# The key and value weight of the second cross attention gets its own place and comes first

## What was changed

The key and value piece moves ahead of the query pieces in the stream. It no longer takes a rotating slot: ScalarE and GpSimd write it to W2, which lies in the memory of the attention's first output chunks once the last chunk has been split (dve_o1 "lo" 15). The queries go to a tensor Q2 beside it. The rounding of the first query piece (now o1+9) stands ahead of the row tiles, that of the second (o1+10) stays at the last tile. TensorE computes keys, then values, then queries.

```diff
-    kinds += [("q2", i) for i in range(2)] + [("kv2", 0)] + [("o2", i) for i in range(2)]
+    kinds += [("kv2", 0)] + [("q2", i) for i in range(2)] + [("o2", i) for i in range(2)]
...
-WHOLE = ("kq", "qx")
+WHOLE = ("kq", "qx", "kv2")
...
+        Q2 = at("Q2", [128, NB, 4, S], F, rQO)
+        W2 = at("W2", [128, 2, PW], R, rQO + 14336)
...
             for c in range(12):
                 o_hi(e, "o1", c + 4)
-                if c % 2:
+                if c % 2 and c < 11:
                     round_w(e, o1 + c // 2 + 3)
...
+            k = piece["kv2", 0][0]
+            e.wait_ge(*upon("dve_o1", "lo", 15))
+            e.wait_ge(*upon(f"sp_stg{k % NSTG}", k))
+            e.activation(W2[:, 0, :], stg[k % NSTG][:, :], ACT.Copy).then_inc(*done("act_kv2"))
+            round_w(e, o1 + 9)
             for t in range(NT):
                 if t == NT - 1:
-                    round_w(e, o1 + 9)
                     round_w(e, o1 + 10)
                 ln_root(e, "ln2", t)
...
         def pool_o1(e):
             o1 = piece["o1", 0][0]
-            for k in range(o1 + 3, o1 + 11):
+            for k in range(o1 + 3, o1 + 8):
+                rest_w(e, k)
+            k = piece["kv2", 0][0]
+            e.wait_ge(*upon("act_kv2"))
+            e.tensor_tensor(W2[:, 1, :], stg[k % NSTG][:, :], W2[:, 0, :].bitcast(F), A.subtract).then_inc(*done("pool_kv2"))
+            freed[k] = ("pool_kv2",)
+            for k in range(o1 + 9, o1 + 11):
                 rest_w(e, k)
...
-        K_BANK, Q_BANK = (7, 0, 1, 2), (3, 7, 0, 1)
+        K_BANK, Q_BANK = (7, 0, 1, 2), (7, 0, 1, 2)
 
         def pe_q2(e):
-            has_w(e, piece["kv2", 0][0])
+            e.wait_ge(*upon("pool_kv2"))
             e.wait_ge(*upon("dve_o1", "kc"))
             for c in range(4):
                 if c:
                     e.wait_ge(*upon("dve_ln", "ln2", K_BANK[c], "lo"))
                 key2(e, c, 0, K_BANK[c])
-            e.wait_ge(*upon("dve_ln", "ln2", 3, "lo"))
+            for b in range(2):
+                e.wait_ge(*upon("dve_ln", "ln2", 3 + b, "lo"))
+                value2(e, b, 3 + b)
             for u in range(4):
-                if u:
-                    e.wait_ge(*upon("act_q2", "k", u - 1))
+                e.wait_ge(*upon("act_q2", "k", u))
                 query2(e, u, Q_BANK[u])
-                if u == 1:
+                if u == 0:
                     ln_turn(e, "ln2", NT - 1, xn[0], NT - 1)
-            e.wait_ge(*upon("act_q2", "k", 3))
-            value2(e, 0, 2)
-            e.wait_ge(*upon("dve_ln", "ln2", 4, "lo"))
-            value2(e, 1, 4)
```

More of the change, by code:

```diff
@@ L1833, in query2_out @@
             e.wait_ge(*upon("pe_q2", "q", u))
-            e.activation(q_at(half, 0, 2 * i + e_), psv(bank), ACT.Copy).then_inc(*done("act_q2", u))
+            e.activation(Q2[:, 4 * half:4 * half + 4, 2 * i + e_, :], psv(bank), ACT.Copy).then_inc(*done("act_q2", u))
         def key2(e, c, half, bank):
-            w = slot(piece["kv2", 0][0])
-            mm3(e, PS[:, bank, 0:HT], w[:, 0, c * 128:(c + 1) * 128], w[:, 1, c * 128:(c + 1) * 128],
+            mm3(e, PS[:, bank, 0:HT], W2[:, 0, c * 128:(c + 1) * 128], W2[:, 1, c * 128:(c + 1) * 128],
                 KC[:, 0, 4 * half:4 * half + 4, :], KC[:, 1, 4 * half:4 * half + 4, :], True, True).then_inc(*done("pe_q2", "k", c, half))
         def value2(e, b, bank):
-            k = piece["kv2", 0][0]
-            w = slot(k)
-            mm3(e, PS[0:S, bank, :], KC[:, 0, b, :], KC[:, 1, b, :], w[:, 0, 512:1024], w[:, 1, 512:1024], True,
+            mm3(e, PS[0:S, bank, :], KC[:, 0, b, :], KC[:, 1, b, :], W2[:, 0, 512:1024], W2[:, 1, 512:1024], True,
                 True).then_inc(*done("pe_q2", "v", b))
-            if b == NB - 1:
-                freed[k] = "pe_q2", "v", b
         def value2_out(e, b, bank):
@@ L1879, in act_q2 @@
             query2_out(e, 0, Q_BANK[0])
+            ln_hi(e, "ln2", NT - 1, NT - 1)
             query2_out(e, 1, Q_BANK[1])
-            ln_hi(e, "ln2", NT - 1, NT - 1)
             query2_out(e, 2, Q_BANK[2])
@@ L1885, in dve_q2 @@
         def dve_q2(e):
+            value2_out(e, 0, 3)
+            value2_out(e, 1, 4)
             ln_lo(e, "ln2", NT - 1, NT - 1)
-            value2_out(e, 0, 2)
-            value2_out(e, 1, 4)
         def pool_q2(e):
@@ L1907, in scores @@
                         p = slice(32 * i, 32 * i + 32)
-                        last = e.matmul(PS[0:S, i, c * S:(c + 1) * S], QO[p, 1 + 2 * w, c, :], K2[p, c, w * S:(w + 1) * S],
+                        last = e.matmul(PS[0:S, i, c * S:(c + 1) * S], Q2[p, w, c, :], K2[p, c, w * S:(w + 1) * S],
                                         start=False, stop=True, skip_group_check=True)
```

## What the kernel has to compute

```python
x = x + _L1_attn_ref(_layernorm(x), Wq, Wk, Wv, Wo)        # 16 heads of 128
x = x + _L1_xattn_ref(_layernorm(x), ctx_512, Wq, Wkv_expand, Wout)
...
def _L1_xattn_ref(q, latent_kv, Wq, Wkv_expand, Wout):      # 16 heads of 32
    qp = q @ Wq.T
    kv = latent_kv @ Wkv_expand.T       # of the context alone, 128 wide
    k, v = jnp.split(kv, 2, axis=-1)
    ...
    scores = jnp.einsum('bhqd,bhkd->bhqk', qh, kh) * inv_sqrt_d
    scores = jnp.where(causal, scores, jnp.finfo(scores.dtype).min)
    attn = jax.nn.softmax(scores, axis=-1)
    out = jnp.einsum('bhqk,bhkd->bhqd', attn, vh)
    return out @ Wout.T
```

## Where the time went without the edit

| what | value |
|---|---|
| median of 3 runs | 1648.77 us |
| profiled execution, its own time | 1647.46 us |
| its span in the trace | 1645.7 us |
| granted clock of TensorE, mean | 0.996 |
| TensorE busy | 1584.0 us, 96% |
| VectorE, ScalarE, GpSimd busy | 57%, 45%, 40% |
| share of TensorE in the chain that ended last | 84% |
| steps of key and query matmuls, 1116.83 to 1121.68 us | 0.37 us each |
| the same form of matmul from 1122.76 us on | 0.21 us each |
| transposition of the last row tile but one | 1109.89 us |

### Its profile

How to read it: one execution, slowest core, us unless ns; L and a number is a source line. 1 busy time by engine, 2 the same in 40 slices (tenths; PEclk the granted TensorE clock), 3 DMA queues, 4 the chain that set the end, 5 groups by cost and what they waited for, 6 DMA issues and landing times.

```text
span 1645.7 us, 24561 instructions
## 1 busy us (share of the span) xinstructions
PE 1584.0 (96%) x9832; PEld 1347.7 (82%) x9832; DVE 937.4 (57%) x1531; ACT 732.5 (45%) x1231; POOL 665.3 (40%) x483
## 2 busy tenths in 40 slices
PE   7999999989999999989999989998989999999998
PEld 7898666878899998768889976876768888888887
DVE  6555664366545455587758667353666455554554
ACT  3113655322587765666511156333545334353342
POOL 3875542440498873421127634112432422212221
PEclk9999999999999999999999999999999999999999
DMA  4110003123222007200002100110011111111111
GB/s 167 52 65 28 2 2 117 56 84 126 97 89 65 14 1 268 93 1 1 1 8 70 52 27 1 50 39 26 21 33 39 49 61 52 45 50 47 53 57 45
DMA packets 28580, 88.52 MB, mean 54 GB/s; under 512 B 4154, under 2 KB 4282, under 8 KB 28215
## 3 DMA queue, kind: packets, MB, share of 16 engines
q1 hardware_dynamic: 28468, 86.96, 15.3%
HBM read 85.11 MB, written 1.84 MB: 53 GB/s over the span
## 4 chain that ended last, share of the span: by engine, by line
PE 84%; DVE 7%; ACT 4%; issue 4%; POOL 1%; ACTq 0%; DVEq 0%; POOLq 0%
PE PS L261 19%; PE PS L263 18%; PE PS L262 18%; PE PS L266 7%; PE PS L1125 4%; PE PS L1462 3%; PE PS L1477 2%; PE PS L561 2%; PE PS L952 1%; PE PS L585 1%; PE PS L1709 1%; PE PS L1697 1%; PE PS L551 1%; PE PS L569 1%; DVE xn L326 1%
## 5 line engine op out<-in xcount | busy, mean ns | idle before, releaser
L307 POOL TENSOR_TENSOR HL<-stg,HL 128x1024 fp32r<-128x1024 f32 (+2 forms) x111 | 243.7, 2197 | 510.1 <-ACT HL L302 492.0
L261 PE MATMUL PS<-XT,HL 128*128 128x448 f32 x608 | 224.7, 370 | 2.9 <-DVE XT L342 2.2
L263 PE MATMUL PS<-XT,HL 128*128 128x448 f32 x608 | 222.6, 366 | 0.0
L262 PE MATMUL PS<-XT,HL 128*128 128x448 f32 x608 | 222.6, 366 | 0.0
L302 ACT ACTIVATE HL<-stg 128x1024 fp32r<-128x1024 f32 (+2 forms) x111 | 104.5, 944 | 215.0 <-PE PS L263 199.2
L261 PE MATMUL PS<-HL,XT 128*128 128x512 f32 (+1 forms) x380 | 137.2, 361 | 2.0 <-POOL HL L307 1.2
L263 PE MATMUL PS<-HL,XT 128*128 128x512 f32 (+1 forms) x380 | 134.2, 353 | 0.0
L262 PE MATMUL PS<-HL,XT 128*128 128x512 f32 (+1 forms) x380 | 134.1, 353 | 0.0
L261 PEld LDWEIGHTS PS<-XT,HL 128*128 128x128 f32 x608 | 114.5, 188 | 15.6 <-DVE XT L342 3.3
L262 PEld LDWEIGHTS PS<-XT,HL 128*128 128x128 f32 x608 | 114.5, 188 | 9.6
L263 PEld LDWEIGHTS PS<-XT,HL 128*128 128x128 f32 x608 | 114.3, 188 | 9.6
(11 more groups left out here) (314 smaller groups left out, 3805.2 us busy)
## 6 DMA issues: line engine op xcount, KB each, us to landing
stg<-in_wst SPq DMA_DIRECT2D x87, 512.0 KB, 3.2
stg<-in_wst SPq DMA_DIRECT2D x16, 352.0 KB, 3.0
stg<-in_wst SPq DMA_DIRECT2D x16, 320.0 KB, 3.0
wsum<-in_wfc SPq DMA_DIRECT2D x8, 512.0 KB, 3.6
wsum<-in_wpj SPq DMA_DIRECT2D x8, 512.0 KB, 3.5
raw<-in_wfc SPq DMA_DIRECT2D x8, 512.0 KB, 6.3
stg<-in_wst SPq DMA_DIRECT2D x16, 256.0 KB, 2.5
raw<-in_wpj SPq DMA_DIRECT2D x7, 512.0 KB, 7.0
```

The costliest lines, as they stand in the source:

```text
L261: e.matmul(out, lh, rh, start=start, stop=False)
L262: e.matmul(out, lh, rl, start=False, stop=False)
L263: return e.matmul(out, ll, rh, start=False, stop=stop)
L307: e.tensor_tensor(slot(k)[:, 1, 0:n], stg[k % NSTG][:, 0:n], slot(k)[:, 0, 0:n].bitcast(F), A.subtract).then_inc(*done("pool_w", k))
```

## On the chip

Run time stayed within half a per cent, down by 0.41%.

| | before | after |
|---|---|---|
| median | 1648.77 us (1647.23 to 1651.67) | 1642.58 us (1641.43 to 1643.11) |
| ratio of after to before, 95% interval | | 0.9959 (0.9947 to 0.9971) |
| span of the profiled execution | 1645.7 us | 1640.8 us |
| granted clock, mean | 0.996 | 0.996 |
| TensorE busy | 1584.0 us | 1583.0 us |

The medians are of five executions of each kernel. TensorE's busy time is nearly the same: what went is waiting.

A forecast was written before the change was run, and what follows sets the result against it. TensorE was taken to bound the kernel (96% of the span). Savings of 5.5 and 0.5 us idle, 2.4 us slow steps and 0.5 us copies, together 8.9, less 1.3 given back, net 7.6 us: 1641.2 us, range 1638.0 to 1644.6.

The forecast's parts named there:

- the stop behind the output projection: After the self attention's last output matmul: TensorE's idle 5.5 us, and 0.5 us around it, are saved.
- cover the preparation of the one weight that is still late: Cross attention start: 2.5 us keys, 1.5 values, 2.5 first queries cover the last query weight's about 1 + 2.4 us.
- The second gain: the clock: First key matmuls: 15 steps at 0.37 us instead of 0.21, so 2.4 us saved.
- a query copy shorter than the value copies: Before the first score matmuls: with values earlier only a query copy is left, 0.5 us saved.
- what is given back in the output stage: Output stage: later root and normalisations beside GpSimd's subtractions, 1.3 us counted for both.
- The late root: Output stage: ScalarE rounds two weights before the first square root and table load; root estimated 0.6 us later.
- The stretching: Output stage: normalisations beside GpSimd's subtractions lengthen; one had taken 1.22 us instead of 0.55 alone.
- strongest way to the other side: Stop moves into output stage, six normalisations lose about 0.7 us each, slow steps reappear: 1644.8 us; within 0.3%: chance 0.11.

## Afterwards

### Why the prediction was right, and where its steps were off

The prediction was 1641.2 us, range 1638.0 to 1644.6; measured were 1642.58 us. The direction was right, and so was the stop as that which goes. Two terms were not, and the means to which the prediction gave the gain, an early preparation of the key and value weight in a place of its own, was one way to it and not a needed one.

**The main cause: the stop behind the output projection goes.** Before, TensorE began the cross attention with the keys, whose weight was the last of two that could be prepared only when the output had released its slots, and it stood idle for 5.54 us. After, the key and value weight is ready some 20 us earlier and the keys follow the output with no idle time. Keys and values also cover the preparation of the one weight that is still late, as the prediction said: the queries follow them without a gap. The prediction had 6.0 us for this; from the last output matmul to the first key matmul it went from 6.50 to 0.70 us, so 5.80 us. That what counts is the moment at which the weight of the first matmuls is ready was shown from both sides. With the key and value weight still in its own place and computed first, but prepared only at the last row tile, 3.31 us stand there. With no place of its own for any weight, and only the order of the stage turned round in the old kernel, so that it begins with the queries whose first weight is ready, it is 0.71 us, and the kernel took 1640.01 us against 1647.58 beside it.

**The second gain: the clock.** In the old trace the granted clock was 0.56 in the 7 us behind the stop, most of it at the lower level (1.2 GHz of 2.4); with the change, with the queries first and, where the weight was prepared late, behind an idle time of only 2.35 us it was 1.00 there. The prediction took 15 steps of 0.37 in place of 0.21 us, 2.4 us. The first 16 steps behind the output took 1122.19 - 1116.08 = 6.11 us before and, with the queries first, 1113.24 - 1109.93 = 3.31 us: 2.8 us. The term was a little short, because the first step behind the stop took 0.54 us against 0.28, and a sixteenth, of 0.34 us, was slow in part. The Trainium skill, "TensorE: Matmul & The Clock Gate", Part 1, says that the throttled state is the default and activity releases it, at 1.2 and 2.4 GHz; the trace agrees in that the steps behind the stop are 0.37 us at first and 0.21 us later, a ratio of 1.8 and not quite 2.

**The step that missed at the end: a query copy shorter than the value copies, 0.5 us.** Nothing was gained there. From the start of the last matmul ahead of the scores to the first score matmul it was 1133.98 - 1132.80 = 1.18 us before and 1129.35 - 1128.11 = 1.24 us after. The prediction counted the copy and overlooked that ScalarE rounds the mask behind it, in order (0.29 us); that rounding had been hidden behind VectorE's copies. The term was also too large in itself: the last value copy took 0.69 us and ended 1.13 us behind that matmul's start, the query copy takes 0.54 us and ends 0.95 us behind it, so without the mask about 0.2 us would have been saved. The clock's 2.8 us less these 0.06 us leave almost nothing open of the 2.80 us that went between the first key matmul and the first score matmul.

**The step that was mis-sized: what is given back in the output stage.** The prediction had 1.3 us for a root that comes 0.6 us late and normalisations stretched by 0.7 us. The late root was right to 0.02 us: with GpSimd's second subtraction held back until the first normalisation was done, and the root left late, the output stage (from the last split of the attention output to the last output matmul) takes 21.59 us, 0.62 us longer than before. The stretching was not right. It was taken as one meeting at the size that a trace had shown, 1.22 us in place of 0.55; but how long such a meeting lasts hangs on when the normalisation starts. Here it started 0.36 us into a subtraction of 2.35 us and took 2.28 us, so 1.73 us were lost and not 0.7. With the rounding of the first query weight moved behind the first root, so that the normalisation starts near the end of one subtraction and ahead of the other, the same work takes 0.60 us and the output stage 21.03 us, against 20.97 before and 23.33 with the change. The two causes fed each other: by being late the root moved the normalisation onto the second subtraction. Its place with the root on time would have been 1092.97 - 1088.61 = 4.36 us behind the last split, at 1094.58 us, ahead of that subtraction's start at 1094.84; this is worked out from the rows, and the two variants bear it out.

The Trainium skill, "SBUF — State Buffer", section "Who interferes with whom", says that VectorE and GpSimd share one pair of ports, held for the whole instruction, that a `tensor_scalar` can take both, and that the other then "fully blocks (not throttle)". The traces agree in the main: of the ten normalisations around this stage, in six traces, that began during a subtraction, nine took longer than 0.55 us (0.60, 0.64, 0.72, 1.22, 1.30, three times 1.31, and 2.28 us), and each of these ended 0.28 to 0.29 us behind the recorded end of that subtraction. The tenth began 0.23 us ahead of the end and took 0.55 us. As they end less than 0.55 us behind it, the records overlap by some 0.3 us; whether the ports come free earlier or GpSimd's recorded end lies late is not shown. By that rule a block is sized as what is left of the other instruction, here less about 0.3 us (1.99 us were left, 1.73 us were lost), and not by a factor.

**The sum.** Predicted: 6.0 + 2.4 + 0.5 - 1.3 = 7.6 us. Measured from the last split of the attention output to the first score matmul (the stage): 5.80 (the stop) + 2.80 (from the first key matmul to the first score matmul: clock and copies) - 2.36 (the output stage) = 6.24 us; by the medians 6.2 us. The prediction's strongest way to the other side, a stop that moves into the output stage and costs four microseconds there, came in part: TensorE did stand idle there, 2.43 us, but once and not six times, and the clock did not fall behind it. The time given for that way did not follow from its own terms either: six times 0.7 us and 2.4 us of slow steps leave 2.3 of the 8.9 us, and not 4.

Open is why the four variants that were run (queries first; root first; second subtraction held; weight prepared late) gained 1.1 to 1.9 us less by their medians than in this stage, and whether the remaining difference between the best two variants is real: the old kernel with the queries first and the changed kernel with the first root ahead of the rounding of the first query weight differ by 0.15 us in the stage and by 1 us in medians whose intervals overlap. Both edits in one kernel were not tried, and the further 0.3 us that the spans hold (1645.7 - 1640.8 + 1.61 = 6.51 us, against 6.24 in the stage) was not followed up.

### What to carry to other kernels

When an engine stops between two stages, ask first what it could do with what is ready; here an order that starts with the ready weight took the stop away as fully as a memory place of its own for the late weight (0.71 and 0.70 us left), and cost nothing in the stage before. When preparation is moved into another stage, place it against that stage's chain instruction by instruction: ahead of a table load it delays what follows, and a GpSimd instruction that has just begun when VectorE wants an all-SBUF `tensor_scalar` costs nearly its whole remainder. One idle time has two prices, its own length and the slow clock behind it: here 5.54 us cost 2.8 us more, while behind 2.35 and 2.43 us the granted clock stayed at 1.00.

### What the runs showed of the hardware that was not expected

- A normalisation (`tensor_scalar`, 128 x 512, float32, SBUF to SBUF) that takes 0.55 us alone took 2.28 us when it began 0.36 us behind a subtraction on GpSimd. Additions of a matmul result (0.69 us) and the statistics (0.69 to 0.70 us) took the same beside a subtraction as alone.
- The block seems to go both ways: where a normalisation was already running or waiting when GpSimd began its next subtraction, that subtraction took 2.52, 2.57 and 2.62 us (kernel before, queries first, weight prepared late), and 2.35 to 2.42 us elsewhere around this stage.
- The table load of ScalarE took 1.28 us; in the changed kernel it began 0.02 us behind the activation ahead of it and let the root start 0.02 us behind its end. The Trainium skill, "ScalarE: Activation LUTs", section "What ACT_TABLE_LOAD costs", has about 1283 ns for the load, which agrees, and a drain of about 1380 ns beside it, which does not show here; the measured 1.3 us in all decides.
- The granted clock also falls for a moment at places that differ between executions, in work that is the same in all the kernels: between 340 and 350 us its mean was 0.83 in three of the six traces and 1.00 in the others, the kernel before among them; between that one and the kernel after this was worth 1.6 us. That is as large as the 0.6 and 1.7 us asked about in the output stage, so they were read from stretches of the trace and not from whole times.
